# One-hot columns of the routing lists laid out in pairs instead of in eights

### What does this kernel compute?

```python
gout = xt @ Wg.T
topv, topi = jax.lax.top_k(gout, K)
w = jax.nn.softmax(topv, axis=-1)
comb = jnp.einsum('tke,tk->te', jax.nn.one_hot(topi, E, dtype=x.dtype), w)
g = jnp.einsum('th,efh->etf', xt, W1) + b1[:, None, :]
v = jnp.einsum('th,efh->etf', xt, W2) + b2[:, None, :]
h = jax.nn.silu(g) * v
eo = jnp.einsum('etf,ehf->eth', h, W3) + b3[:, None, :]
out = jnp.einsum('eth,te->th', eo, comb)
```

### Which lines change?

The views of the one-hot tiles change their order. Before, the eight choices of a chunk lay innermost, so that one choice's columns had a step of 8 bf16 elements, 16 bytes. Now two choices lie innermost, and one choice's columns have a step of 4 bytes. Numbers of elements and of instructions stay; the VectorE operations take a pattern of one dimension more. One wait of VectorE on its own semaphore is added ahead of the first tile's bias.

```diff
--- before.py
+++ after.py
@@ -287,7 +287,7 @@
         top = view(1, ROWTILES, NE)
         topi = view(1, ROWTILES, NE, dt=U32)
         choice = view(1, TOPK, ROWTILES)
-        lane_hot = view(1, 2, P, HOT, dt=BF16)
+        lane_hot = view(1, HOT, P, 2, dt=BF16)
         used[1] -= 2 * HOT * P // 2
         past = xgT_space[:, 0:LIST_COLS * NE].rearrange("p (t e) -> p t e", e=NE)
         onehot = view(1, TOPK, ROWTILES * NE)
@@ -299,9 +299,9 @@
         slot = view(1, TOPK, ROWTILES)
         slot_i, tile_i, lane_i = (view(1, TOPK * ROWTILES, dt=I32) for _ in range(3))
         tile_f, lane_f = view(1, TOPK * ROWTILES, dt=BF16), view(1, TOPK * ROWTILES, dt=BF16)
-        tile_hot = view(1, 2, LIST_COLS, HOT, dt=BF16)
-        code_hot = [view(1, 2, LIST_COLS, HOT, dt=BF16) for _ in range(2)]
-        iota_m, rowtile_b = view(1, P, HOT, dt=BF16), view(1, ROWTILES, dt=BF16)
+        tile_hot = view(1, HOT, LIST_COLS, 2, dt=BF16)
+        code_hot = [view(1, HOT, LIST_COLS, 2, dt=BF16).rearrange("p (a b) c m -> p a b c m", a=2) for _ in range(2)]
+        iota_m, rowtile_b = view(1, P, 2, dt=BF16), view(1, ROWTILES, dt=BF16)
         hi_s, code, empty = view(1, LIST_COLS), view(1, LIST_COLS), view(1, LIST_COLS)
         expert_f = view(1, LIST_COLS)
         expert = sb("expert", [P, LIST_COLS], I32)
@@ -753,7 +753,8 @@
                 pe.wait_ge(r_low, c + 1)
                 pe.wait_ge(r_high, c + 1)
                 for m in range(HOT):
-                    last = mm(PS[:, 2, 0:2 * LIST_COLS].rearrange("p (a b) -> p a b", a=2), lane_hot[:, c % 2, :, m], code_hot[c % 2][:, :, :, m],
+                    last = mm(PS[:, 2, 0:2 * LIST_COLS].rearrange("p (a b) -> p a b", a=2), lane_hot[:, (c % 2 * HOT + m) // 2, :, m % 2],
+                              code_hot[c % 2][:, :, m // 2, :, m % 2],
                               start=c == 0 and m == 0, stop=(c + 1) * HOT + m == ROWTILES * TOPK + HOT - 1)
                 last.then_inc(r_list, 1)
             for e in range(6, NE):
@@ -971,7 +972,7 @@
                 if c >= 2:
                     act.wait_ge(r_list, c - 1)
                 act.wait_ge(r_tile, c + 1)
-                A(code_hot[c % 2][:, 0], tile_hot[:, c % 2], ACT.Copy, scale=cst[:, low:low + 1]).then_inc(r_low, 1)
+                A(code_hot[c % 2][:, 0], tile_hot[:, c % 2 * HOT // 2:(c % 2 + 1) * HOT // 2], ACT.Copy, scale=cst[:, low:low + 1]).then_inc(r_low, 1)
 
 
 
@@ -1320,7 +1321,7 @@
                         best_two(k * n, min((k + 1) * n, ROWTILES - TT))
                     if k == TT - 1:
                         out_mean_var(r)
-                        V.tensor_copy(iota_m, cst[:, C_IOTA:C_IOTA + P].unsqueeze(2).to_broadcast([P, P, HOT])).then_inc(r_iota, 1)
+                        V.tensor_copy(iota_m, cst[:, C_IOTA:C_IOTA + P].unsqueeze(2).to_broadcast([P, P, 2])).then_inc(r_iota, 1)
                         V.tensor_copy(rowtile_b, cst[:, C_CODE:C_CODE + ROWTILES]).then_inc(r_iota, 1)
                         x2_rows(r, 0)
                         x2_rows(r, 1)
@@ -1389,13 +1390,19 @@
                 first = c * HOT % ROWTILES
                 if c >= 2:
                     ve.wait_ge(r_list, c - 1)
-                V.tensor_tensor(tile_hot[:, c % 2], iota_m[:, 0:LIST_COLS], tile_f[:, cols].unsqueeze(1).to_broadcast([P, LIST_COLS, HOT]),
-                                ALU.is_equal).then_inc(r_tile, 1)
-                V.tensor_tensor(lane_hot[:, c % 2], iota_m, lane_f[:, cols].unsqueeze(1).to_broadcast([P, P, HOT]),
-                                ALU.is_equal).then_inc(r_lane, 1)
+                half = slice(c % 2 * HOT // 2, (c % 2 + 1) * HOT // 2)
+
+                def pairs(columns, n):
+                    return columns.rearrange("p (a m) -> p a m", m=2).unsqueeze(2).to_broadcast([P, HOT // 2, n, 2])
+
+                def numbers(n):
+                    return iota_m[:, 0:n].unsqueeze(1).to_broadcast([P, HOT // 2, n, 2])
+
+                V.tensor_tensor(tile_hot[:, half], numbers(LIST_COLS), pairs(tile_f[:, cols], LIST_COLS), ALU.is_equal).then_inc(r_tile, 1)
+                V.tensor_tensor(lane_hot[:, half], numbers(P), pairs(lane_f[:, cols], P), ALU.is_equal).then_inc(r_lane, 1)
                 ve.wait_ge(r_tile, c + 1)
-                V.tensor_tensor(code_hot[c % 2][:, 1], tile_hot[:, c % 2],
-                                rowtile_b[:, first:first + HOT].unsqueeze(1).to_broadcast([P, LIST_COLS, HOT]), ALU.mult).then_inc(r_high, 1)
+                V.tensor_tensor(code_hot[c % 2][:, 1], tile_hot[:, half], pairs(rowtile_b[:, first:first + HOT], LIST_COLS),
+                                ALU.mult).then_inc(r_high, 1)
 
             ve.wait_ge(r_list, ROWTILES * TOPK // HOT)
             done(V.tensor_copy(hi_s, PS[:, 2, LIST_COLS:2 * LIST_COLS]))
@@ -1463,6 +1470,7 @@
             gate_places()
             pick_gate(*tile(0, 0))
             scatter_places()
+            ve.wait_ge(r_sca, 1)
             ve.wait_ge(s_w3, 16 * 2)
             gate_bias(*tile(0, 0))
             pick_gate(*tile(0, 1))
```

### What did one profiled run look like?

How to read it: one execution, slowest core, us unless ns; L and a number is a source line. 1 busy time by engine, 2 the same in 40 slices (tenths; PEclk the granted TensorE clock), 3 DMA queues, 4 the chain that set the end, 5 groups by cost and what they waited for, 6 DMA issues and landing times.

```text
span 1435.6 us, 27299 instructions
## 1 busy us (share of the span) xinstructions
PE 1303.4 (91%) x8200; PEld 926.1 (65%) x8200; DVE 986.3 (69%) x3237; ACT 724.7 (50%) x1899; POOL 579.0 (40%) x838
## 2 busy tenths in 40 slices
PE   5798999899899899999999989988999999999990
PEld 4455676576576576566567656564688888888870
DVE  5698668767767767867866875768655555555554
ACT  2466656656646646666665664756322222222224
POOL 0235425425424523533542542420344454445434
PEclk9699999999999999999999999997899999999995
DMA  8000000000001001000000000066476777777667
GB/s 253 16 3 14 30 31 16 31 31 16 31 1 45 31 1 45 1 31 31 16 30 31 16 2 30 1 220 192 105 150 149 148 147 152 150 149 148 149 115 241
DMA packets 75755, 107.67 MB, mean 75 GB/s; under 512 B 12800, under 2 KB 40960, under 8 KB 75488
## 3 DMA queue, kind: packets, MB, share of 16 engines
q1 hardware_dynamic: 61984, 87.25, 22.5%
q0 software_dynamic: 13632, 18.69, 7.7%
HBM read 83.87 MB, written 22.05 MB: 74 GB/s over the span
## 4 chain that ended last, share of the span: by engine, by line
PE 69%; DVE 14%; ACT 9%; issue 6%; DMA 2%; POOL 0%; SPq 0%; DVEq 0%; ACTq 0%; POOLq 0%
PE PS L776 14%; PE PS L679 10%; PE PS L798 9%; PE PS L663 7%; PE PS L590 6%; ACT arena L870 5%; PE PS L653 5%; DVE arena L1123 4%; PE PS L516 4%; PE PS L579 2%; ACT w2H L846 2%; PE PS L790 2%; PE PS L542 2%; DVE w1H L1132 2%; PE PS L508 1%
## 5 line engine op out<-in xcount | busy, mean ns | idle before, releaser
L1556 POOL TENSOR_SCALAR arena<-arena 128x512 f32<-128x512 f32 (+3 forms) x512 | 276.6, 545 | 422.4 <-DVE arena L1128 419.4
L870 ACT ACTIVATE arena<-arena 128x512 f32<-128x512 f32 (+3 forms) x512 | 285.6, 559 | 173.1 <-DVE arena L1123 169.1
L1123 DVE CUSTOM_DVE_ANT_0 arena<-PS,cst 128x512 f32<-128x512 f32 (+3 forms) x512 | 243.5, 476 | 10.0 <-PE PS L653 9.7
L663 PE MATMUL PS<-cst,arena 128*128 128x128 f32 x1280 | 226.1, 289 | 19.5 <-ACT arena L894 8.8
L663 PEld LDWEIGHTS PS<-cst,arena 128*128 128x128 f32 x1280 | 142.3, 143 | 102.0 <-issue 47.9
L653 PE MATMUL PS<-w2H 64*128 64x512 f32 (+3 forms) x1536 | 190.9, 354 | 15.6 <-DVE arena L1123 13.5
L1590 POOL DMA_INDIRECT sum_rows<-arena,scatter_l x71 | 112.5, 1585 | 182.2 <-DVE arena L1458 135.3
L992 ACT ACTIVATE hT<-PS 128x512 f32<-128x512 f32 x71 | 42.4, 597 | 275.2 <-PE PS L790 275.2
L653 PEld LDWEIGHTS PS<-w2H 64*128 64x128 f32 x1536 | 116.5, 188 | 82.0 <-DVE arena L1123 52.3
L894 ACT ACTIVATE arena<-PS 128x512 f32<-128x512 f32 (+3 forms) x256 | 110.0, 430 | 109.1 <-PE PS L663 109.0
L679 PE MATMUL PS<-arena 128*64 128x512 f32 (+3 forms) x1024 | 155.8, 445 | 10.2 <-DVE w2H L1034 7.6
(11 more groups left out here) (175 smaller groups left out, 2237.2 us busy)
## 6 DMA issues: line engine op xcount, KB each, us to landing
arena<-in_b SPq DMA_DIRECT2D x142, 256.0 KB, 4.5
arena<-in_xT SPq DMA_DIRECT2D x8, 512.0 KB, 4.1
arena<-in_cT SPq DMA_DIRECT2D x8, 512.0 KB, 5.2
arena<-in_x SPq DMA_DIRECT2D x8, 512.0 KB, 3.9
x_rows<-arena SPq DMA_DIRECT2D x8, 512.0 KB, 3.6
sum_rows<-arena SPq DMA_DIRECT2D x8, 512.0 KB, 4.7
arena<-in_W1T SPq DMA_DIRECT2D x1, 4096.0 KB, 24.4
arena<-in_W3T SPq DMA_DIRECT2D x1, 4096.0 KB, 16.8
```

What stands on the lines that cost most here:

```text
L663: last = nc.tensor.transpose(PS[:, 4 + e, j * P:(j + 1) * P], prob[:, u % BUFS, j * P:(j + 1) * P], ident)
L870: A(prob[:, b, 0:n], prob[:, b, 0:n], ACT.Exp, bias=smin[:, b:b + 1], scale=-1.0, accum_out=ssum[:, b:b + 1]).then_inc(a_e, 1)
L1123: V.tensor_tensor_reduce(prob[:, b, 0:n], PS[:, score_bank(r, u), 0:n], cst[:, C_MASK + SEQ - n:C_MASK + SEQ], 1.0, 3.0 * FAR, ALU.add, AL ...
L1556: G.tensor_scalar(prob[:, b, 0:n], prob[:, b, 0:n], sinv[:, b:b + 1], 1.0, ALU.mult, ALU.mult).then_inc(g_n, 1)
```

### What were the times without the change?

| what | us |
|---|---|
| median of three runs (lowest, highest) | 1442.72 (1439.89, 1443.23) |
| the profiled execution: its time, its span | 1437.43, 1435.6 |
| busy in the span: TensorE, VectorE, ScalarE, GpSimd | 1303.4, 986.3, 724.7, 579.0 |
| first VectorE operation of the chunks starts (L1392); of the second chunk | 993.63; 994.98 |
| first matmul of the lists starts; VectorE reads their sums | 995.21; 1012.31 |
| VectorE's last rest of W1 ends; first matmul of the expert tiles | 1020.04; 1020.25 |
| granted clock of TensorE, 990 to 995 us, 1000 to 1012.3 us, 1020 to 1060 us | 1.00, 0.50, 1.00 |

### Faster or slower?

| what | before | after |
|---|---|---|
| median of 19 runs, us (lowest, highest) | 1440.06 (1434.79, 1445.48) | 1434.71 (1429.85, 1437.41) |
| profiled execution: time of it, span, us | 1437.43, 1435.6 | 1434.71, 1432.9 |
| first VectorE operation of the lists to the reading of their sums | 993.63 to 1012.31: 18.68 | 995.91 to 1007.79: 11.88 |
| from there to the first transposes of the expert tiles | to 1020.25: 7.94 | to 1015.74: 7.95 |
| from there to the first down product (L798, after L799) | to 1028.99: 8.74 | to 1026.93: 11.19 |

A forecast was written before the change was run, and what follows sets the result against it. TensorE was taken to bound the kernel nearly everywhere, including the lists. List matmuls ending near 1006.7 instead of 1012.3 save 5.6 us, less up to 1 us given back: 1437.3 us, between 1433.5 and 1441.5.

The forecast's parts named there:

- TensorE sets the pace of the lists: Routing lists: 64 matmuls run without a gap for 17.07 us; a step of 4 bytes gives about 140 ns per matmul.
- the cost of the step: List matmuls of 146 columns: 267 ns against 122 ns at unit step, so 16 bytes seems to cost 145 ns each.
- The 267 ns of the forecast: Lists of the kernel before: time for each matmul of 146 columns, from 17.07 us for 64, at a granted clock of 0.50.
- VectorE sets the pace next: Lists after the change: VectorE's three operations set 1.45 us per chunk, where a chunk took 2.11 us; TensorE needs 1.1 us.
- a handshake of two buffers: Lists: allowance in VectorE's chunk time, 1.45 us taken where its first two chunks, which wait for nothing, start 1.35 us apart.
- The operations of VectorE keep their durations: VectorE's three list operations stay at 462, 684 and 456 ns, as the innermost step stays one element.
- The forecast's way to a slower kernel: Lists: VectorE loses its double rate on pairs, about 2.6 us per chunk, lists end 3.4 us later, 1446 us; chance of slower 0.05.
- The added wait of VectorE on its own semaphore: The extra wait that the change adds on VectorE: claimed to cost about nothing.
- What is given back: Behind the lists: TensorE's rest products for two experts may end last if the clock stays low, giving back up to 1 us.
- The sum: Whole kernel: lists end 5.6 us earlier, up to 1 us given back; 1437.3 us predicted, chance 0.62 of faster by over 0.3%.

### Why was the prediction right, and where it was not?

**The main cause.** A matmul of 146 bf16 columns, 16 bytes apart in the moving operand, took 264 ns from start to start at a granted clock of 0.50, and 263 ns at 1.00; with columns 4 bytes apart it took 116 ns at 0.50, about the 122 ns estimated for unit step (the second matmul of each chunk starts early, after 76 to 80 ns), and 69 ns at 1.00. The 64 matmuls of the routing lists had kept VectorE waiting for 4.5 us; with the change VectorE waits for them only ahead of the sums, 0.90 us, and the stage shrank from 18.68 to 11.88 us. It is the moving operand alone: with only that one in pairs the kernel took 1434.26 us (ratio 0.9953, 0.9933 to 0.9974), and with only the stationary one in pairs 1442.98 us (0.9996, 0.9973 to 1.002), at 259 ns per matmul.

Columns 8 bytes apart lie between the two: a matmul took 133 ns at a granted clock of 1.00 and 134 at 0.50, against 69 and 116 at 4 bytes, so at a clock of 1.00 the runs show about half the rate of 4 bytes.

**TensorE sets the pace of the lists, the step of 16 bytes is the reason, and a matmul takes about 140 ns after: right.** It was 116 ns. The forecast put the cost of the step at 145 ns per matmul; measured it is 264 - 116 = 148 ns at the clock of 0.50, and 263 - 69 = 194 ns at 1.00. The 145 were worked out from bf16 matmuls of 256 columns with unit step at the clock of 0.50, 0.18 us from the first start to the second (at 983.01 us) and 0.21 us on to the third:

```profile
983.22 1.91 PE L731 MATMUL PS<-arena,cst 128*128 128x512 f32 x2
```

That is the comparison that such a forecast wants, and it rightly took the longer distance: the first is short, as at the start of each chunk of the lists (76 to 80 ns, then 120 to 125). The 267 ns of the forecast for the kernel before were 17.07 us over 64 with the last matmul's tail in it; from start to start it is 264. That the clock of 0.50 had no part in those 264 ns (263 at 1.00) was in the trace of before and wasn't used.

**VectorE sets the pace next: right; its pace: forecast too slow by 6%.** The forecast was 1.45 us per chunk of eight matmuls, and the eight chunks started 9.55 / 7 = 1.36 us apart, almost the 1.35 us of the two chunks that wait for nothing. It had added a handshake of two buffers that hardly bound, since the matmuls of a chunk were done sooner than taken. With the last chunks' matmuls at a clock of 1.00 (0.71 us for eight) the lists saved 6.80 us where 5.6 were forecast.

**The operations of VectorE keep their durations: right.** 1024 bf16 elements took 682 ns, against 684 before, with pairs innermost and one dimension more, and 1024 float32 elements 1216 ns. That the innermost step of one element is what keeps the duration was the forecast's reason; no run tries another step. The forecast's way to a slower kernel, in which VectorE needs 1217 ns for 1024 elements as it does for float32, didn't come about. The added wait of VectorE on its own semaphore, forecast at nothing, shows no cost either: the kernel with only the stationary operand in pairs has it too, at a ratio of 0.9996.

**What is given back: the wrong place and too small.** This is the step that failed. The forecast had up to 1 us lost where TensorE's rest products for two experts would run at a low clock and end last. They ran at a clock of 1.00 and ended 3.57 us before VectorE was ready. In that pause TensorE had no work, and the first expert tiles ran at a granted clock of 0.50: 11.19 us from the first transposes to the first down product, against 8.74. So 2.45 us were lost between these two traces, behind the stretch that the forecast looked at. With four unused products added to fill the pause the clock stayed at 1.00 and the stage took 8.77 us. The median of that kernel, 1433.75 us, is only 0.96 us under the changed kernel's, and the intervals of the two ratios overlap, so what the loss is worth in the whole time isn't shown. Nor is it shown that the kernel before always keeps its clock there: both its traces, of 1437.43 and 1439.03 us, lie below its median.

**The sum: right with two errors that nearly cancel.** The list stage gained 1.2 us more than forecast, and 2.45 us were given back instead of up to 1. The net of the trace is 4.34 us, the medians differ by 5.35 us, and 1434.71 us lies in the forecast range of 1433.5 to 1441.5 us around 1437.3. Against the median of three runs known beforehand, 1442.72 us, the forecast was a saving of 5.4 us; with 19 runs the kernel before stands at 1440.06 us, and the miss of 2.6 us in the time after is about that shift of the starting point. That the saving of 5.4 us is met so closely (5.35 between the medians, 5.9 by the ratio) is luck in part, as the gain in the lists was 1.2 us larger than forecast and the loss behind them over 1.4 us larger.

### What carries over to other kernels?

Price a strided operand of TensorE per column from start to start, against a matmul of unit step at the same granted clock, and look at the moving operand first: here the steps of 16 bytes in place of 4 cost 148 of 264 ns at a clock of 0.50, 5 of them by the stationary operand. Then look for the same matmul at the other level of the clock: 264 ns at 0.50 and 263 at 1.00 are not set by TensorE's clock. At 0.50 a step of 8 bytes seemed to cost little (134 ns against 116 with 4 bytes), and at 1.00 it was 133 against 69. The layout with the pairs innermost kept VectorE's 682 ns for 1024 elements (684 before) and gave TensorE its columns 4 bytes apart, so the choice was not between the two. Where a stage gets faster on TensorE, ask how long TensorE then waits for the next engine: behind the wait of 3.57 us here the first expert tiles ran at a clock of 0.50.

### What did the runs show of the hardware?

- Moving columns of bf16 at steps of 4, 8 and 16 bytes gave 116, 134 and 264 ns for 146 columns at a granted clock of 0.50, and 69, 133 and 263 ns at 1.00. At 8 and 16 bytes the clock made no difference, so the fall of the clock within the lists cost the kernel before nothing there (263 ns ahead of it, 264 behind).
- Weight loads of 128 bf16 columns lasted 106 ns in the median with a step of 4 bytes, 124 with 8 and 144 with 16, in the kernels with both operands in one layout. With the moving operand in pairs and the stationary one in eights they lasted 162 ns, and the matmuls were 121 ns apart instead of 116 at a clock of 0.50, by the first start of a chunk (111 to 117 ns instead of 76 to 80), and 79 instead of 69 at 1.00. With the moving operand in eights, loads of 144 ns went with matmuls 264 ns apart, and loads of 126 ns (the stationary operand alone in pairs) with 259.
- The granted clock fell to 0.50 within the lists in every trace, behind a pause of TensorE of 1.5 to 1.8 us ahead of their first matmul. With the moving columns 16 bytes apart it stayed there to the end of the lists (0.50 in both traces of the kernel before, 0.51 with the stationary operand alone in pairs), with TensorE busy without a gap. It also stayed at 0.50 with the moving operand alone in pairs (999.2 to 1007.3 us) and with a step of 8 bytes (998.6 to 1006.7 us). In the changed kernel, with pauses of 0.2 to 0.6 us ahead of the chunks, it came back within the lists (1.00 from 1006.4 us on), as it did with products added behind them (1.00 from 1009.8 us on with seven, from 1001.4 us on with four). What decides it was not isolated.
- A float32 product of 512 columns stands as two matmuls of 0.44 us each in the trace at a clock of 1.00, 0.88 us in all.
